# Four of eight state pairs through TensorE instead of three, the D term on the diagonal, and VectorE one product ahead

## The diff under test

Units 1, 3, 5 and 7 of a tile get their input from TensorE, in place of 1, 4 and 6. The `u * D` term is now added by TensorE: ScalarE makes a diagonal of D for each tile, and four matmuls of `uy` with it open the sum in `ybank`. `finish_y` becomes one VectorE product with `silu(z)`, and GpSimd's `gate` is gone. VectorE makes its `times_b` products one ahead, in tile 0 not ahead until unit 6. The B and C broadcasts are issued in another order, and there are 12 in place of 13, since one B group fewer is stored. GpSimd makes four B diagonals in place of three, two of them ahead of the recurrence.

```diff
-    TURNED = (1, 4, 6)
+    TURNED = (1, 3, 5, 7)
...
-        FINISH_AT, GATE_Y_AT = [6] * (CT - 2) + [5], [7] * (CT - 2) + [5]
+        FINISH_AT = [6] * (CT - 2) + [5]
+        DIAGONAL_AT = 5
+        DIAGONALS_AT = (0, 1)
...  # SyncE, broadcasts of B and C
-            for part, g in ([pg for i, k in enumerate(later) for pg in (("C", i), ("B", k))] + [("C", g) for g in range(len(later), NG)]
-                            + [("B", 0)]):
+            urgent = [("C", 0), ("B", later[0]), ("B", later[1]), ("C", 1), ("C", 2)]
+            others = [pg for i, k in enumerate(later[2:]) for pg in (("B", k), ("C", 3 + i))]
+            for part, g in urgent + others + [("C", g) for g in range(1 + len(later), NG)] + [("B", 0)]:
...  # TensorE, reduce(u)
+                if k == 0:
+                    pe.wait_ge(S["d_diag"], c + 1)
+                    for t in range(TT):
+                        pe.matmul(ybank[:, t * P:(t + 1) * P], uy[:, c, t * P:(t + 1) * P], d_diag, start=(t == 0), stop=False)
...  # ScalarE, at unit 5 of the tile before
+            def diagonal_of_d(c):
+                if c:
+                    act.wait_ge(S["reduced"], (c - 1) * UN + 1)
+                else:
+                    act.wait_ge(S["x_biased"], TT)
+                act.activation(d_diag, ident[:, :], ACT.Identity, scale=column("d_par", c)).then_inc(S["d_diag"], 1)
...  # VectorE, finish_y(c)
-                dve.scalar_tensor_tensor(uy[:, c, :], uy[:, c, :], column("d_par", c), bank_of(name), ALU.mult, ALU.add).then_inc(is_evacuated(name)[0], 1)
+                dve.wait_ge(*silu_done(c))
+                dve.tensor_tensor(uy[:, c, :], bank_of(name), sz[:, c, :], ALU.mult).then_inc(is_evacuated(name)[0], 1)
...  # VectorE, the unit loop
-                    coming = next_on_dve(u) if on_dve(u) else next_on_dve(next_on_dve(u))
-                    while u and made < min(coming, LAST) and next_on_dve(made) // UN <= (u + 1) // UN:
+                    if c == 0 and k < UN - 2:
+                        coming = u if on_dve(u) else made
+                    else:
+                        coming = next_on_dve(u)
+                    while u and made < coming <= LAST and next_on_dve(made) // UN <= (u + 1) // UN:
...  # VectorE, the last unit, each half
-                dve.scalar_tensor_tensor(y, y, column("d_par", CT - 1), w[:, 0, :], ALU.mult, ALU.add).then_inc(S["hc_last"], 1)
-                dve.wait_ge(S["hc_last"], 3 * half + 3)
-                dve.tensor_tensor(y, y, last_bank[:, ts], ALU.add).then_inc(S["y_raw"], 1)
+                dve.tensor_tensor(y, w[:, 0, :], last_bank[:, ts], ALU.add).then_inc(S["y_raw"], 1)
...  # GpSimd
             diagonals(0)
+            diagonals(1)
...
-            def gate(c):
-                pool.tensor_tensor(uy[:, c, :], uy[:, c, :], sz[:, c, :], ALU.mult).then_inc(S["y_done"], 1)
...
-                    if u == 0:
-                        for p in range(1, NP_):
-                            diagonals(p)
+                    if u in DIAGONALS_AT:
+                        diagonals(2 + DIAGONALS_AT.index(u))
```

More of the change, by code:

```diff
@@ L140, in build @@
         assert len(work) == WR
+        d_diag = place("bo", P)
         yT_sb, dtu_sb = place("bq", T), place("bv", T)
@@ L169, in build @@
             "wo_mm", "x1_done", "xh_done", "xhT_mm", "xmT_done", "in_mm", "conv_a", "conv_tap", "u_done",
-            "zeros_made", "a_ready", "turned_ready", "bx_done", "scanned", "hc_done", "hc_last", "reduced", "y_raw", "y_done", "first_dt_mm", "first_dt_read", "dtu_done", "dt_abs", "sp_step", "dt_done",
+            "zeros_made", "d_diag", "a_ready", "turned_ready", "bx_done", "scanned", "hc_done", "hc_last", "reduced", "y_raw", "y_done", "first_dt_mm", "first_dt_read", "dtu_done", "dt_abs", "sp_step", "dt_done",
             "wq_hi", "wq_lo", "wv_hi", "wv_lo", "winx_hi", "winx_lo", "xnT_hi", "xnT_lo", "xmT_hi", "xmT_lo",
@@ L451, in run @@
                         pe.wait_ge(S["gate_folded"], c + 1)
-                        pe.wait_ge(S["y_done"], c + 1)
+                        pe.wait_ge(*is_evacuated(f"Y{c}"))
                         mm = pe.matmul(out, uy[:, c, t * P:(t + 1) * P], w_out[:, c, :], **ends)
@@ L507, in late_o @@
                 pe.wait_ge(S["gate_folded"], c + 1)
-                pe.wait_ge(S["y_done"], c + 1 if c < CT - 1 else CT + t // 2)
+                if c < CT - 1:
+                    pe.wait_ge(*is_evacuated(f"Y{c}"))
+                else:
+                    pe.wait_ge(S["y_done"], 1 + t // 2)
                 return pe.matmul(o_bank(t), uy[:, c, t * P:(t + 1) * P], w_out[:, c, :], start=(c == (HALF if t < 2 else MIDDLE)), stop=(c == CT - 1))
@@ L537, in reduce @@
                             mm = pe.matmul(ybank[:, t * P:(t + 1) * P], work[u % WR][:, n, t * P:(t + 1) * P], ident[:, :], is_transpose=True,
-                                           start=(k == 0 and n == 0 and t == 0), stop=(k == last and n == NU - 1 and t == TT - 1))
+                                           start=False, stop=(k == last and n == NU - 1 and t == TT - 1))
                     else:
@@ L628, in _ @@
                 act.activation(eqT[:, m, :], bankA[:, m, :], ACT.Identity).then_inc(S["eqT_sb"], 1)
+            diagonal_of_d(0)
             act.preload_act_table_set("silu_and_others")
@@ L740, in _ @@
                         decay_of_turned(TURNED[0])
+                    if k == DIAGONAL_AT and c < CT - 1:
+                        diagonal_of_d(c + 1)
                     if k == UN - 1 and c < CT - 1:
@@ L990, in _ @@
             dve.wait_ge(S["scanned"], LAST + 1)
-            dve.wait_ge(S["y_done"], CT - 1)
             dve.wait_ge(*silu_done(CT - 1))
@@ L996, in _ @@
                 dve.tensor_tensor(w, w, c_bc[:, N - NU:N, ts], ALU.mult).then_inc(S["hc_last"], 1)
-                dve.wait_ge(S["hc_last"], 3 * half + 1)
+                dve.wait_ge(S["hc_last"], 2 * half + 1)
                 dve.tensor_tensor(w[:, 0, :], w[:, 0, :], w[:, 1, :], ALU.add).then_inc(S["hc_last"], 1)
-                dve.wait_ge(S["hc_last"], 3 * half + 2)
-                dve.scalar_tensor_tensor(y, y, column("d_par", CT - 1), w[:, 0, :], ALU.mult, ALU.add).then_inc(S["hc_last"], 1)
-                dve.wait_ge(S["hc_last"], 3 * half + 3)
+                dve.wait_ge(S["hc_last"], 2 * half + 2)
                 dve.wait_ge(S["reduced"], LAST)
-                dve.tensor_tensor(y, y, last_bank[:, ts], ALU.add).then_inc(S["y_raw"], 1)
+                dve.tensor_tensor(y, w[:, 0, :], last_bank[:, ts], ALU.add).then_inc(S["y_raw"], 1)
                 dve.wait_ge(S["y_raw"], half + 1)
@@ L1080, in copy_dtu @@
                 pool.tensor_tensor(dtu_sb, dt[:, c % DTS, :], uy[:, c, :], ALU.mult).then_inc(S["dtu_copied"], 1)
-            def gate(c):
-                pool.wait_ge(*is_evacuated(f"Y{c}"))
-                pool.wait_ge(*silu_done(c))
-                pool.tensor_tensor(uy[:, c, :], uy[:, c, :], sz[:, c, :], ALU.mult).then_inc(S["y_done"], 1)
             for c in range(CT):
@@ L1107, in _ @@
                         copy_dtu(c + 1)
-                    if c and k == GATE_Y_AT[c - 1]:
-                        gate(c - 1)
 def kernel(**inputs):
```

## The computation

```python
# ahead of it: linear attention with LayerNorm and modulation, then x = x + hh
shift, scale, gate = split(silu(c) @ ada_w.T + ada_b)
xn = layernorm(x) * (1 + scale) + shift              # 512 steps x 512
x_in, z = split(xn @ in_proj_w.T)                    # 1024 channels each
u = silu(causal_conv4(x_in) + conv_b)
dt_r, B, C = split(u @ x_proj_w.T)                   # rank 64, 16 states, 16 states
dt = softplus(dt_r @ dt_proj_w + dt_proj_b)
A = -exp(A_log)
h[t] = h[t-1] * exp(dt[t] * A) + (dt[t] * u[t]) * B[t]   # 1024 channels x 16 states
y[t] = sum over the 16 states of h[t] * C[t]
y = (y + u * D_param) * silu(z)
out = x + gate * (y @ out_proj_w.T)
```

## The kernel as it stood

| | |
|---|---|
| median of 3 runs | 368.19 us (366.65 to 370.64) |
| profiled execution | 363.33 us, span of its slowest core 361.5 us |
| spans of the 8 cores | 355.5 to 361.5 us |
| granted clock of the 8 cores | 0.880 to 0.947 |
| TensorE busy | 319.1 us (88%) |
| VectorE busy | 307.4 us (85%) |
| GpSimd busy | 234.8 us (65%) |
| ScalarE busy | 190.2 us (53%) |
| chain that ended last | TensorE 42%, VectorE 28%, DMA 15%, issue 8%, DMA queue of SyncE 5% |

### Its profile

The page is one execution under the profiler, slowest core; times in us unless marked ns, Lnnn a source line. Parts: engine busy times, 40 slices in busy tenths (PEclk is TensorE's granted clock), DMA queues, the critical chain, the costliest instruction groups (busy, mean ns, idle before and its releaser), DMA issues.

```text
span 361.5 us, 4443 instructions; the slowest of 8 cores (355.5 to 361.5 us)
## 1 busy us (share of the span) xinstructions
PE 319.1 (88%) x1614; PEld 239.8 (66%) x1614; DVE 307.4 (85%) x314; ACT 190.2 (53%) x356; POOL 234.8 (65%) x136
## 2 busy tenths in 40 slices
PE   6999999798989997949978978988979979959896
PEld 2888889643878635348767676667757756758752
DVE  5688974898469946588999999999799999899966
ACT  3633685532045346436955859774589557254400
POOL 3294631494000006379799999999999999899650
PEclk9988888888868877886898989998999998978999
DMA  7997998910000008998000000000000000000003
GB/s 212 327 337 201 346 318 308 283 51 0 2 0 3 0 24 198 203 271 284 16 2 0 0 2 0 3 0 0 3 0 2 0 0 2 0 2 0 0 3 116
DMA packets 6199, 31.80 MB, mean 88 GB/s; under 512 B 705, under 2 KB 833, under 8 KB 4130
## 3 DMA queue, kind: packets, MB, share of 16 engines
q1 hardware_dynamic: 6032, 31.39, 29.3%
q10 hardware_dynamic: 146, 0.13, 0.1%
HBM read 30.40 MB, written 1.11 MB: 87 GB/s over the span
## 4 chain that ended last, share of the span: by engine, by line
PE 42%; DVE 28%; DMA 15%; issue 8%; SPq 5%; ACT 1%; POOL 0%; DVEq 0%
DVE arena L988 16%; PE bankA L522 9%; DMA arena<-in_b_out 8%; DMA arena<-bc_d 7%; PE bankB L537 6%; PE bankB L456 4%; DVE arena L938 4%; DVE arena L791 4%; SPq L299 3%; PE bankB L509 2%; PE bankB L439 2%; PE bankA L330 2%; PE bankB L330 2%; PE bankA L471 2%; PE bankB L453 1%
## 5 line engine op out<-in xcount | busy, mean ns | idle before, releaser
L1095 POOL TENSOR_TENSOR arena<-arena 128x1024 f32<-128x1024 f32 x63 | 148.3, 2364 | 22.8 <-DVE arena L988 22.5
L988 DVE TENSOR_TENSOR_SCAN arena<-bankA,arena 128x1024 f32<-128x1024 f32 x40 | 90.9, 2274 | 0.1
L522 PE MATMUL bankA<-arena 128*128 128x128 f32 x384 | 55.4, 305 | 28.1 <-DVE arena L988 27.4
L522 PEld LDWEIGHTS bankA<-arena 128*128 128x128 f32 x384 | 51.7, 215 | 38.8 <-issue 35.2
L537 PEld LDWEIGHTS bankB<-ident,arena 128*128 128x128 f32 x496 | 62.4, 151 | 11.7 <-issue 11.2
L706 ACT ACTIVATE bankA<-arena,neg_a 128x511 f32<-128x511 f32 x80 | 51.7, 678 | 34.7 <-DVE arena L988 34.6
L537 PE MATMUL bankB<-ident,arena 128*128 128x128 f32 x496 | 68.5, 289 | 0.1
L938 DVE TENSOR_TENSOR arena<-bankB,arena 128x1024 f32<-128x1024 f32 x39 | 47.0, 1206 | 12.5 <-DMA arena<-bc_d 8.5
L988 DVE TENSOR_TENSOR_SCAN arena<-decay,bankA 128x1024 f32<-128x1024 f32 x24 | 54.7, 2277 | 2.0 <-issue 1.1
L706 ACT ACTIVATE decay<-arena,neg_a 128x511 f32<-128x511 f32 x48 | 31.8, 710 | 23.5 <-DVE arena L988 23.5
L791 DVE SCALAR_TENSOR_TENSOR arena<-arena 128x1024 f32<-128x1024 f32 x20 | 36.9, 1867 | 1.4 <-issue 1.2
(11 more groups left out here) (159 smaller groups left out, 501.7 us busy)
## 6 DMA issues: line engine op xcount, KB each, us to landing
arena<-bc_d SPq DMA_DIRECT2D x13, 512.0 KB, 16.9
arena<-in_w_emb SPq DMA_DIRECT2D x4, 1024.0 KB, 20.3
arena<-in_w_ada SPq DMA_DIRECT2D x4, 1024.0 KB, 31.6
w_inx<-in_w_inx SPq DMA_DIRECT2D x1, 2048.0 KB, 16.2
arena<-in_w_gate SPq DMA_DIRECT2D x1, 2048.0 KB, 8.9
w_inz<-in_w_inz SPq DMA_DIRECT2D x1, 2048.0 KB, 16.5
arena<-in_w_out SPq DMA_DIRECT2D x1, 2048.0 KB, 28.9
arena<-in_x SPq DMA_DIRECT2D x4, 256.0 KB, 4.3
```

The costliest lines, as they stand in the source:

```text
L522: mm = pe.matmul(slot[u % SLOTS][:, n, t * P:(t + 1) * P], dtuT[:, c % 2, t * P:(t + 1) * P], b_diag[p][:, t, n, :], start=True, stop=True)
L988: dve.tensor_tensor_scan(flat(work[u % WR]), flat(decay_of), flat(put_in), 0.0, ALU.mult, ALU.add).then_inc(S["scanned"], 1)
L1095: pool.tensor_tensor(work[u % WR], work[u % WR], c_bc[:, NU * k:NU * (k + 1), :], ALU.mult).then_inc(S["hc_done"], 1)
```

## Timing with the edit

Change in run time: +3.5%.

| | before | after |
|---|---|---|
| median | 367.57 us (366.65 to 370.64, 4 runs) | 381.1 us (379.96 to 383.81, 4 runs) |
| profiled execution | 363.33 us, span 361.5 us | 379.96 us, span 378.2 us |
| spans of the 8 cores | 355.5 to 361.5 us | 372.0 to 378.2 us |
| granted clock of the 8 cores | 0.880 to 0.947 | 0.893 to 0.963 |

The change made the kernel slower: ratio 1.0348, 95% interval 1.0278 to 1.0418. In some executions the cores of one die, sometimes of both, show a lower granted clock than the others and the time is some per cent longer; medians are of all executions, ratios of those that it did not make clearly longer.

The account below looks back on a forecast made before the run. VectorE and TensorE were taken to bound the recurrence in turn. 6 us from tiles 1 to 7 and about 1 us from tile 0, together about 7 us, gave 361.5 us, 8 times in 10 between 354.5 and 369.

Parts of the forecast that it names:

- VectorE is relieved of one product a tile: In the recurrence VectorE loses one product of 1.2 us a tile; seven full tiles give 8.4 us if nothing else limits.
- TensorE gets 2.7 us a tile more: In each tile TensorE gains a turned unit of 1.79 us and the D term of 0.9 us, 2.7 us together.
- It would need 24.7 us: just under the old tile: TensorE's need per tile after the change: about 22 us busy of a 25 us tile, plus the new work.
- each of tiles 3 to 6 gains 0.6 us, tiles 1, 2 and 7 gain 1.2 us: In tiles 3 to 6 TensorE sets the pace, 0.6 us each; in 1, 2, 7 VectorE's relief shows, 1.2 us each.
- The clock would hold or rise a little: TensorE idles less before turned units, so the granted clock, 0.91 in one stretch, holds or rises a little.
- Tile 0 gains 1 us: In tile 0 one transfer less and B products not fetched early return about 1 us of the DMA waits.
- The strongest way to the other side: At clock 0.91 TensorE needs 27 us; four tiles lose 2 us each: 376 us; slower by over 1%: 0.13.

## Review

### Why the prediction was wrong

Forecast were 361.5 us, 354.5 to 369 us, a gain; measured were 381.1 us, a loss of 3.5%. The main cause of the loss is the order in which the engines hand to each other, once turned units stand at 1, 3, 5 and 7. Two waits for ScalarE, which were laid out for turned units 1, 4 and 6, and one loop through TensorE and VectorE held the recurrence back by far more than the saved product gives. With ScalarE's two operations moved, 12.9 of the 16.1 us that the change had added came back on the cores whose granted clock over the span was 0.92 or more (358.9 us for the kernel before, run beside these experiments, 375.0 us with the change, 362.1 us with the two moved). With only the turned units put back to 1, 4 and 6 and all the rest of the change kept, the kernel took 365.5 us, 0.9956 of the time before (0.9880 to 1.0032).

- **VectorE is relieved of one product a tile: right, and worth nothing by itself.** A B product takes 1.12 us start to start, and VectorE's busy time fell from 307.4 to 295.9 us. But its waits in the recurrence rose from 5.2 to 23.3 us.
- **TensorE gets 2.7 us a tile more: right in size.** Turned matmuls of a unit take 1.78 us start to start, the D matmuls 0.89 us.
- **"It would need 24.7 us: just under the old tile", so each of tiles 3 to 6 gains 0.6 us, tiles 1, 2 and 7 gain 1.2 us: this is the step that failed.** It compared sums of work with the tile time, and took a tile to last as long as its busier engine works. Tiles 3 to 6 lasted 26.3 to 29.5 us where they had taken 24.4 to 26.0 us, and tiles 1 and 2 lasted 26.3 and 26.1 us in place of 24.6 and 24.5, while TensorE was busy 18.8 of 20 us and VectorE 16.2 at full clock. What sets a tile is a chain that passes from engine to engine in fixed program order. Three parts of it were shown:
  - ScalarE made the decay of the next tile's unit 1 ahead of that of unit 0, and it now had to wait for the last scan, of unit 7. VectorE stood 1.5 us at each boundary, 11.0 us in all. With unit 0's decay put first alone, this fell to 0.7 us and the kernel took 373.1 us.
  - ScalarE evacuated the finished sum behind the decay of unit 4, which now waits for the scan of unit 2. TensorE stood up to 1.9 us ahead of the D matmuls and delivered unit 5 late. With the evacuation one unit earlier alone, VectorE's waits for turned matmuls fell from 10.9 to 2.6 us; the kernel took 374.6 us, and 368.6 us in the profiled execution, where no core had a low clock.
  - With both, the kernel took 372.6 us. A tile with two long jobs (tiles 3 to 6, a half job in each of the first four units) then takes 25.47 us, 16.95 us of them from TensorE's matmuls for unit 1 to the scan of unit 5 and 8.52 us of VectorE's units 5 to 7. With the D matmuls also left out, such a tile took 24.57 us, less by just their 0.89 us, and the tile with one long job did not change. So in the forecast it was wrong to spread TensorE's 2.7 us over the tile. The work that counts lies between unit 1 and unit 5, where four half jobs also are.

  The two waits for ScalarE do not add up. On the cores at 0.92 or more the mean span was 363.6 us with the decays in the new order alone, 364.1 us with the early evacuation alone and 362.1 us with both. Tiles 1 to 6 together took 151.3 us before the change and 160.5 us with it on such cores, and 150.6, 151.8 and 149.1 us in these three kernels. So either alteration alone brings nearly all of it back, though the other wait stays; by what path is not shown.
- **The clock would hold or rise a little: right for most cores, and the price of a low one was left out.** On the cores at 0.92 or more the granted clock over the span rose, from 0.934 to 0.947 before to 0.955 to 0.963 in the changed kernel. Other cores were near 0.8 for a long stretch: two in the kernel before, up to about 178 us; four in the changed one, two of them up to 178 us and two up to 236 us. On these last two TensorE was busy 47 to 48 of 50 us from 170 to 220 us, against 42 to 43 on the two of the kernel before, but a lower clock by itself makes the same work last longer, and with three turned units again two cores were at 0.78 in that stretch too. So the busier TensorE is not shown to be the reason. What such a core costs did show: with ScalarE's order mended, a core at 0.81 took 6.5 us more for tiles 1 to 3 than a core at 1.00 of the same execution; on each die two cores were at 0.81 and the two others at 1.00. The Trainium skill, "TensorE: Matmul & The Clock Gate", section "Seeing it yourself", tells of a peak-current limiter that takes a whole die to 13/16 of the full clock once three of its cores run dense matmuls. The level agrees, 13/16 is 0.81. The reach does not, as it was two cores of each die, and the measurement decides. This price is not new with the change: over 13 executions on that chip the cores of the kernel before that were below 0.92 took 366.1 us and its others 358.9 us, 7.2 us apart; with ScalarE's order mended the two kinds were 6.5 us apart.
- **Tile 0 gains 1 us: wrong.** It took 33.6 us in place of 31.5. The DMA waits did nearly vanish (8.5 us to 0.7 us), but two things ate up what they gave. The wait at the boundary to tile 1 came in: with the decay of unit 0 put first, tile 0 took 31.5 us, so this is the 2.2 us of loss. And two turned units stand early in tile 0, where the matmuls of unit 3 stand behind two whole Z projections; this wait stayed when the decays were put in order (4.5 us). TensorE and VectorE of the changed kernel, core 0 (L460 is Z, L529 the turned matmuls):

```profile
147.20 8.66 PE L460 MATMUL bankB<-arena,w_inz 128*128 128x512 f32 x16
155.69 2.31 PE L529 MATMUL bankA<-arena 128*128 128x128 f32 x16
...
158.10 2.29 DVE L1013 TENSOR_TENSOR_SCAN arena<-decay,bankA 128x1024 f32<-128x1024 f32 x1 [4.91 <-PE bankA L529]
```

  The Trainium skill, "TensorE: Matmul & The Clock Gate", section "Step-by-step: what each phase is for", says that matmuls stay in program order and only weight loads are pulled ahead. This trace agrees: the unit's scan waited 4.91 us while TensorE finished Z and then these matmuls. No run moved them. With turned units 1, 4 and 6 again, so without a turned unit 3, tile 0 took 29.4 us on the cores at 0.92 or more, against 30.7 us before the change and 32.7 us with it.
- **The end was not in the forecast at all.** Unit 63 became a turned one, and its matmuls wait for the scan of unit 61 with all last products behind them. That made the stretch behind the last scan 17.6 us in place of 14.9. With ScalarE's order mended and these matmuls issued 2.6 us of work later, it was 14.7 us, and the kernel as a whole was level with the one before the change (1.0015, interval 0.9945 to 1.0085; cores at 0.92 or more 359.5 us, against 359.8 us before the change on the same chip).
- **The strongest way to the other side, 376 us by TensorE falling behind,** named the right engine pair and fell short by 5 us. It charged the loss to a low clock and to long jobs, and did not look at what ScalarE's own order waits for.

What stays open: the 1.4 us ahead of the first scan, for which the runs differ core by core as much as that; whether the loss comes with the fourth turned unit or with the places 3, 5 and 7, which only changed together; and why either move of ScalarE's work alone gives back nearly all that both give.

### What to carry to other kernels

When units of a recurrence move from one engine to another, list for every operation of every engine in program order which unit it waits for, before and after. An operation placed "one ahead" for the old pattern may now wait for the last unit of the tile, and it holds all that is behind it on its engine. Then add up the chain around the loop and not the work of each engine: here 24.3 us of TensorE's and 24.0 us of VectorE's work made a tile of 25.5 us, and 0.9 us of matmuls taken out of that chain gave 0.9 us, where in a tile that the chain did not bind they gave nothing. Waits cannot simply be added up as a price either: one that showed 11.0 us was worth 2.0 us once the other was mended. And compare cores at a like clock before a ratio of whole runs: the slowest core sets the time, in every kernel here, that before the change too, the cores with a low clock took 2 to 10 us more in the mean, and which cores have one differs from execution to execution.

### What the runs showed of the hardware

A core's granted clock can stay between its two levels (1.2 and 2.4 GHz), and by pairs of cores. In the kernel with both alterations of ScalarE's order cores 2, 3, 6 and 7 were at 0.81 from 170 to 220 us, cores 0, 1, 4 and 5 at 1.00, and from 250 to 340 us all were at 0.98 to 1.00. It is not a mix of fast and slow groups: at 0.81 the matmuls of one turned unit took 2.13 to 2.25 us start to start, group after group, against 1.78 to 1.86 us at 1.00. TensorE had been busy 48.1 of 50 us in that stretch of the slower cores, so it was not idling that held them there, and the clock rose with TensorE busy without a gap before and after. Core 2 in two stretches, columns as in the earlier trace rows:

```profile
226.00:232.00 6.00, 6.00 (x27) 3.81 (x27) 6.00 (x4) 5.96 (x9) 5.06 (x4) 0.81 0.00 0
238.00:244.00 6.00, 6.00 (x45) 5.04 (x45) 3.68 (x3) 4.67 (x9) 5.63 (x4) 1.00 0.00 0
```

Nor does the kernel seem to set it. In seven of the eight traces some cores had such a stretch (one trace had none), always both of a pair (0 and 1, 2 and 3, 4 and 5, or 6 and 7), and it began at about 17 or about 76 us of the span and ended about 160 us later, near 178 or near 236 us (one core's at 171). So it was in the kernel before (cores 0 and 1, 17 to 177 us), in the changed kernel (cores 4 and 5 early, cores 0 and 1 late) and with three turned units again (cores 4 and 5, 75 to 234 us; core 4 here):

```profile
170.00:220.00 50.00, 46.26 (x276) 39.12 (x276) 48.82 (x30) 31.60 (x55) 43.30 (x22) 0.78 0.05 19
```

What starts it, no run here shows. The late one is the dearer, as it covers tiles 1 to 3 of the recurrence: with the decay of unit 0 put first alone, the pair that had it late took 370.0 us and the pair that had it early 364.1 us in one execution.

The periods at 1.00 repeated to 0.01 us over cores and tiles (25.46 and 25.47 us; 24.57 and 24.58 us), so a change of 0.9 us a tile can be read from a trace, where the times of whole runs, with intervals 1.4 to 4.2 per cent wide, would hardly show it.
